# A scan and feed-forward kernel: five lead states on GpSimd, exps in two PSUM banks, and the order of the weight scale, signs and own fills

## The chip, the cores and the metric

The kernel runs on the eight cores of one Trainium2 chip, as one program with different inputs. Nothing is exchanged between cores. The time is the device time in microseconds (us) of the slowest core. An engine works through its own queue in order, and semaphores order the engines against each other.

## What is computed

Four sequences of 1024 rows with 512 channels pass through a selective scan with 16 states a channel, and then through two layers with ternary weights and quantised inputs, each block with a residual:

```python
x = x + attn(layernorm(x))        # the selective scan
x = x + ffn(layernorm(x))         # two ternary "bitlinear" layers, gelu between

# attn
x_dbl = einsum('bld,ed->ble', x, W_xproj)       # 64 for delta, 16 for B, 16 for C
delta = softplus(einsum('blr,dr->bld', dlt, W_dt) + b_dt)
A = -exp(A_log)
h = exp(delta * A) * h + delta * B * u          # along the sequence, per channel and state
y = sum over states of h * C
return y + x * D_param

# ffn
gamma = mean(abs(w))
w_hat = sign(round(w / (gamma + eps))) * gamma
```

## The kernel before

Each core has half a sequence of 512 rows as its own part. A core with a second half also needs the state that the first half leaves, so every core first works through a *lead* part, the 512 rows before its own, in reversed order (zeros where there are none). Of the lead only the final state is wanted. It is the sum over the rows of (B x delta x u) times exp(A x the sum of deltas), so no scan is needed: for each of the 16 states n and 4 channel groups a, 64 steps, VectorE multiplies a 128x512 product by a 128x512 exp and adds up along the row (L1235, L1238), which gives one column of `hst`.

**Two ways to the product.** For the states of `LEAD_DIAG` PE makes it in PSUM as a *fill* (`by_diagonal`, L891): eight matmul rows for D times u transposed (`dut`) against diagonals of B that GpSimd builds, one set of four for a state (`diagonal`, L482). PE has three banks for it in the lead stage (`LEAD_FILLS`). For the last `N_DIRECT` states GpSimd multiplies delta x u by B directly (`direct`, L496); B comes through DRAM, broadcast to all partitions in `b_wide`, which lies over `hh`. The exps of the first kind go into a ring of eight buffers in `w` (`decay`, L648). Those of the second kind go into a single PSUM bank, `fill[3]`, so each waits until the step before it of this kind is done (`decay_direct`, L656). `POOL_STEPS` says which of the 64 steps are of the second kind.

**What goes on beside it.** An order written out by hand (`AT`) puts other work between the 64 steps, each entry on its engine's queue ahead of (on PE behind) the step of that number. The own part's chain goes through it: transposes (`own_ut`, L828), their copies (`evac_ut`, L601), the product with `wx` (`make_dc`, L835), B transposed (`make_bt`, L843), z (`make_z`, L853), softplus in pieces (`abs_z` L621, `exp_z` L625, `one_plus` L1124, `correction` L463 on GpSimd, `positive` L1137, `log_z` L633, `add_ln` L1144), delta x u (`du`, L474 on GpSimd) and its transposes (`own_dut`, L874, `evac_dut`, L642). So does the scale of the first four weight pieces: sums of magnitudes (`magnitudes`, L1160 on VectorE for pieces 0, 1, 3, L597 on ScalarE for piece 2), gamma (a matmul at L970 behind PE's step 40, four small operations from L1165 on at VectorE's step 49), rounding on GpSimd (`round_weights`, L301), and the signs, of pieces 0 and 2 on ScalarE (L306) and of 1 and 3 in two passes on VectorE (L311, L313). SP may load C over such a piece (`cb`) once its signs are made.

**The prelude** ahead of step 0 has the layer norms, the lead's own z and softplus on all engines, and the running sums of delta (`dsum`, L1155). VectorE has two magnitude sums there (pieces 0 and 1).

**The own stage** follows. VectorE scans (L1264) 64 combinations of state and group, the last ones in halves, each from `hst`; `da` are its exps from ScalarE, its input is a fill (by transposes of `bs`, L899, or by diagonals); GpSimd, and VectorE for every eighth, multiplies by C (L539, L1249), and PE adds up in `y` (`gather`, L917). `gather` of run r - 3 follows fill r. The D times u term is put into `y` first, 32 products (`skip`, L908), which in the kernel before stand on PE's queue ahead of own fill 0. The FFN stage follows from about 195 us on.

Of the kernel before, what the change touches and what calls it, by code (L numbers as in the profile page):

```python
# [11 lines left out]
P = 128  # L12
# [14 lines left out]
def build(nc, x_own, x_lead, wx_t, wdt_t, b_dt, a_log, d_param, w_pieces, out):  # L27
# [5 lines left out]
    ND = D // P  # L33
# [23 lines left out]
    N_DIRECT = 4  # L57
# [4 lines left out]
    POOL_STEPS = [4, 6, 9, 11, 14, 16, 19, 21, 25, 29, 33, 37, 41, 46, 51, 57]  # L62
    lead_steps = []
    made = [0, 0]
    for i in range(STEPS):
# [52 lines left out]
    with ExitStack() as ctx:  # L118
# [63 lines left out]
        b_wide = hh  # L182
# [7 lines left out]
        da_direct = fill[LEAD_FILLS]  # L190
# [192 lines left out]
        with nc.Block() as block:  # L383
            @block.sync
            def _(sp):
# [18 lines left out]
                sp.dma_start(b_wide[:, :, :].rearrange("p n t -> p (n t)"),  # L404
# [188 lines left out]
            def _(act):  # L593
# [5 lines left out]
                def evac_ut(c, g):  # L599
                    act.wait_ge(ut_full, c * ND + GROUPS[c][g][1])  # L600
                    nc.scalar.activation(ut[:, c, channels(c, g)], y[:, channels(c, g)], ACT.Copy).then_inc(ut_ready, 1)  # L601

                def evac_dc(c):
# [8 lines left out]
                    nc.scalar.activation(dc[0:ONE, :], (fill[3] if c == LEAD else y[:, 0])[0:ONE, :], ACT.Copy).then_inc(dc_ready, 1)  # L612
# [37 lines left out]
                def decay_direct(k, a, n):  # L650

                    if k == 0:
                        act.wait_ge(z_ready, ND)
                    else:
                        act.wait_ge(step_done, step_of_direct[k - 1] + 1)
                    nc.scalar.activation(da_direct, dsum[:, a, 0:CH], ACT.Exp, scale=neg_a[:, a, n:n + 1]).then_inc(exp_ready, 1)  # L656

                def scale_b(m, t):

                    n = OWN_SCALED[m]  # L660
                    if t == 0:
                        if m >= BS:
# [157 lines left out]
            def _(pe):  # L820
                def own_ut(a):
# [3 lines left out]
                    if a == 2:  # L825
                        pe.wait_ge(dsum_ready, ND)
                    for t in range(NT):
                        i = nc.tensor.transpose(y[:, a, t * P:(t + 1) * P], work[OWN][:, t * D + a * P:t * D + (a + 1) * P], ident[:, :])  # L828
                    i.then_inc(ut_full, 1)

                def make_dc(c, a):
# [3 lines left out]
                    i = nc.tensor.matmul((fill[3] if c == LEAD else y[:, 0])[0:ONE, :], wx[:, a], ut[:, c, a],  # L835
# [584 lines left out]
```

## Time and profile before

| what | value |
|---|---|
| time, median of 3 runs | 266.48 us (266.27 to 266.52) |
| the profiled execution's own time | 266.09 us |
| its span, slowest core (core 0) | 264.3 us |
| spans of the eight cores | 260.6 to 264.3 us |
| mean granted TensorE clock by core | 0.974 to 0.987 |
| lead steps on VectorE, core 0 | 38.06 to 104.87 us |
| first own scan, core 0 | 107.82 us |
| last own product ends | near 195.5 us |

The page shows one execution on the slowest core. Times in the timeline are from the span's start. PE's matmuls are pipelined, so a row of eight with 1.06 us is followed by the next 0.88 us after its start. A VectorE step takes 0.69 us, and the next starts 0.61 us after it. The granted clock is 1.00 at 2.4 GHz and 0.50 at 1.2 GHz. A square bracket at the end of a timeline row gives the idle time before it and what ended it; "<-issue" names nothing that the profile shows.

### The profile page before, as it was taken

Reading aid. Unit: us, or ns where it says so; the run is one execution under the profiler, and the core shown is the slowest. Engines: PE = TensorE matmul, PEld = TensorE weight load, DVE = VectorE, ACT = ScalarE, POOL = GpSimd, SP = SyncE. Lnnn points to the kernel's source line nnn. Section 1 sums busy time; section 2 is a strip of 40 time slices with the busy share of each in tenths; the row PEclk is TensorE's granted clock in tenths of the full one; section 3 lists DMA queues with packets and bytes.
Section 4 is the critical chain, followed back from the end, with each engine's and each line's share of the span. In section 5 each row is a group of like instructions: output and inputs, shape, how many; then the busy total and the mean of one; then the engine's idle time right before and its main releaser. Section 6 shows DMA issues by size and latency. Waiting matters only on the chain. (4 is left out here: it accounts for less than half of the span.)

```text
span 264.3 us, 4571 instructions; the slowest of 8 cores (260.6 to 264.3 us)
## 1 busy us (share of the span) xinstructions
PE 230.7 (87%) x1584; PEld 180.8 (68%) x1584; DVE 222.8 (84%) x363; ACT 193.2 (73%) x311; POOL 170.8 (65%) x190
## 2 busy tenths in 40 slices
PE   6689679999689949779898898988899998899996
PEld 6438579779689939669777796875754444555575
DVE  2769998868799796699999999999999799879441
ACT  1149377789978979999697988988707899895310
POOL 4233887739959990499989999898387883040100
PEclk9999889999799977999999999999999999999999
DMA  7969500000000039996000000000000000000202
GB/s 164 278 249 330 149 1 2 6 0 4 0 1 2 0 105 300 310 312 247 1 0 2 1 2 0 0 2 1 2 1 0 0 2 1 0 2 0 79 10 72
DMA packets 4672, 17.47 MB, mean 66 GB/s; under 512 B 1237, under 2 KB 1493, under 8 KB 2986
## 3 DMA queue, kind: packets, MB, share of 16 engines
q1 hardware_dynamic: 4650, 17.18, 20.7%
q8 instruction: 13, 0.21, 0.3%
q14 instruction: 9, 0.07, 0.1%
HBM read 16.09 MB, written 1.09 MB: 65 GB/s over the span
## 5 line engine op out<-in xcount | busy, mean ns | idle before, releaser
L539 POOL TENSOR_TENSOR pp<-hh,cb 128x512 f32<-128x512 f32 (+1 forms) x62 | 73.5, 1215 | 18.7 <-DVE hh L1264 17.4
L648 ACT ACTIVATE w<-delta,neg_a 128x512 f32<-128x512 f32 x64 | 45.4, 713 | 9.4 <-DVE hh L1264 9.0
L917 PE MATMUL y<-ident,pp 128*128 128x128 f32 x256 | 42.0, 282 | 10.3 <-POOL pp L539 6.2
L891 PE MATMUL dbu<-dg,dut 128*128 128x128 f32 x320 | 44.0, 291 | 1.9 <-DVE w L1238 1.8
L891 PEld LDWEIGHTS dbu<-dg,dut 128*128 128x128 f32 x320 | 41.9, 207 | 4.4 <-issue 4.4
L1264 DVE TENSOR_TENSOR_SCAN hh<-w,hst,aux 128x512 f32<-128x512 f32 (+1 forms) x40 | 42.8, 1099 | 0.8 <-POOL pp L539 0.5
L917 PEld LDWEIGHTS y<-ident,pp 128*128 128x128 f32 x256 | 27.9, 141 | 20.2 <-POOL pp L539 17.6
L1264 DVE TENSOR_TENSOR_SCAN hh<-w,hst,dbu 128x512 f32<-128x512 f32 (+1 forms) x32 | 36.8, 1189 | 2.9 <-PE dbu L899 2.9
L665 ACT ACTIVATE bs<-dut,bt 128x512 f32<-128x512 f32 x48 | 33.7, 708 | 0.0
L891 PE MATMUL aux<-dg,dut 128*128 128x128 f32 x192 | 27.6, 290 | 6.7 <-POOL dg L482 4.0
L648 ACT ACTIVATE w<-dsum,neg_a 128x512 f32<-128x512 f32 x48 | 31.8, 709 | 0.4 <-DVE dsum L1155 0.4
L891 PEld LDWEIGHTS aux<-dg,dut 128*128 128x128 f32 x192 | 25.3, 204 | 8.3 <-POOL dg L482 4.5
L1004 PE MATMUL y<-w,delta 128*128 128x512 f16 x128 | 29.4, 379 | 1.5 <-DVE delta L1325 1.5
L482 POOL TENSOR_TENSOR dg<-ident,bt 128x512 f32<-128x512 f32 x16 | 18.7, 1168 | 14.2 <-PE dbu L891 9.1
L1238 DVE SCALAR_TENSOR_TENSOR w<-w,dbu 128x512 f32<-128x512 f32 x32 | 21.4, 683 | 6.7 <-PE dbu L891 5.4
L1052 PE MATMUL aux<-w,cb 128*128 128x512 f16 (+1 forms) x128 | 26.8, 353 | 0.0
L1004 PEld LDWEIGHTS y<-w,delta 128*128 128x128 f16 x128 | 12.3, 98 | 15.2 <-DVE delta L1325 2.5
L496 POOL TENSOR_TENSOR pp<-work_lead,hh 128x512 f32<-128x512 f32 x16 | 20.2, 1279 | 0.0
L1052 PEld LDWEIGHTS aux<-w,cb 128*128 128x128 f16 x128 | 12.5, 98 | 9.0
L656 ACT ACTIVATE aux<-dsum,neg_a 128x512 f32<-128x512 f32 x16 | 11.0, 685 | 8.6 <-DVE pp L1235 8.6
L899 PE MATMUL aux<-ident,bs 128*128 128x128 f32 x104 | 16.6, 274 | 0.6 <-DVE hh L1264 0.6
L782 ACT ACTIVATE cb<-y 128x512 f16<-128x512 f32 x12 | 7.0, 592 | 10.9 <-PE y L1035 10.9
(179 smaller groups left out, 424.2 us busy)
## 6 DMA issues: line engine op xcount, KB each, us to landing
cb<-in_w_pieces SPq DMA_DIRECT2D x4, 1024.0 KB, 10.4
cb<-c_dram SPq DMA_DIRECT2D x4, 1024.0 KB, 8.2
xl<-in_x_lead SPq DMA_DIRECT2D x4, 256.0 KB, 4.1
xo<-in_x_own SPq DMA_DIRECT2D x2, 512.0 KB, 9.6
hh<-b_dram SPq DMA_DIRECT2D x1, 1024.0 KB, 7.4
work_lead<-in_w_pieces SPq DMA_DIRECT2D x1, 1024.0 KB, 10.7
dsum<-in_w_pieces SPq DMA_DIRECT2D x1, 1024.0 KB, 13.9
xl<-in_w_pieces SPq DMA_DIRECT2D x1, 1024.0 KB, 16.8
```

The lines of the kernel that those rows point to most:

```text
L482: nc.gpsimd.tensor_tensor(dg[:, j % 2], ident[:, :].unsqueeze(1).to_broadcast([P, NT, P]), bt[:, c, :, n:n + 1].to_broadcast([P, NT, P]), ...
L496: nc.gpsimd.tensor_tensor(pp[:, k % 4], work[LEAD][:, a * CH:(a + 1) * CH], b_wide[:, n - DIRECT[0]], ALU.mult).then_inc(direct_done, 1)
L539: nc.gpsimd.tensor_tensor(pp[:, r % 4, lo:hi], hh[:, r % 4, lo:hi], cb[:, n // per, n % per * CH + lo:n % per * CH + hi], ALU.mult).then_i ...
L648: nc.scalar.activation(da[:, g % DA], source, ACT.Exp, scale=neg_a[:, a, n:n + 1]).then_inc(exp_ready, 1)
L665: nc.scalar.activation(bs[:, m % BS, t * D:(t + 1) * D], dut[:, OWN, t], ACT.Copy, scale=bt[:, OWN, t, n:n + 1]).then_inc(bs_ready, 1)
L891: i = nc.tensor.matmul(fill[bank_of(f)][:, t * P:(t + 1) * P], dut[:, c, t, a * P:(a + 1) * P], dg[:, j % 2, t], start=True, stop=True)
L899: i = nc.tensor.transpose(fill[bank_of(f)][:, t * P:(t + 1) * P], bs[:, m % BS, t * D + a * P:t * D + (a + 1) * P], ident[:, :])
L917: i = nc.tensor.matmul(y[:, t, a * P:(a + 1) * P], pp[:, r % 4, t * P:(t + 1) * P], ident[:, :], is_transpose=True, start=False, stop=(s = ...
L1004: m = nc.tensor.matmul(zb[:, k], part[:, i, a * P:(a + 1) * P], w1[:, a, k * 512:(k + 1) * 512], start=(v == 0 and a == 0), stop=(v == 1 a ...
L1052: m = nc.tensor.matmul(acc[:, cols], part[:, i % 2, q * P:(q + 1) * P], w2[:, q, cols], start=(k == 0 and v == 0 and a == 0), stop=(k == H ...
L1238: nc.vector.scalar_tensor_tensor(da[:, i % DA], da[:, i % DA], 1.0, fill[bank_of(k)], ALU.mult, ALU.mult, accum_out=hst[:, s:s + 1]).then_ ...
L1264: nc.vector.tensor_tensor_scan(hh[:, r % 4, lo:hi], da[:, (STEPS + s) % DA, lo:hi], fill[bank_of(fill_of_own[r])][:, lo:hi], hst[:, s:s + ...
```

## The change

- GpSimd makes the products of five states instead of four, 20 instead of 16; PE makes 44 fills instead of 48 and GpSimd one diagonal set fewer. Nine of the 20 come within the first 21 steps.
- In these 21 steps the exps of every second GpSimd step go to the bank `y[:, 3]`, the others to `fill[3]`, so each waits for the step of its kind before last. The own part's transposes then use the banks 0 and 1 twice (groups 2 and 3 wait for the first copy), its product with `wx` goes to bank 2, z of groups 2 and 3 wait for gamma and for the last exp in bank 3.
- `b_wide` lies over the last five rows of `bs` instead of `hh`; ScalarE's second set of scaled B waits for all 20 products.
- VectorE's magnitude sums stand at steps 6, 10 and 14 (before: prelude, ahead of step 0, and step 7). PE's gamma matmul stands behind step 15 and no longer waits for the own z, and VectorE's part at step 17.
- Rounding stands at steps 22, 26, 55, 60 (before 55, 56, 58, 61), signs at 26, 30, 59, 63 (before 62, 56, 62, 62).
- Own transposes start one step earlier, and the first copy of them three steps.
- `skip` stands behind own fill 3 instead of ahead of own fill 0.

```diff
-    N_DIRECT = 4
+    N_DIRECT = 5
...
-    POOL_STEPS = [4, 6, 9, 11, 14, 16, 19, 21, 25, 29, 33, 37, 41, 46, 51, 57]
+    POOL_STEPS = [4, 6, 8, 10, 12, 14, 16, 18, 20, 24, 28, 32, 36, 40, 43, 46, 50, 54, 57, 60]
+    OWN_Z_STEP = 21
...
-        pe_ut0=3, pe_ut1=4, pe_ut2=4, pe_ut3=7, pe_dc0=9, pe_dc1=10, pe_dc2=10, pe_dc3=12, pe_bt=14, pe_z0=17, pe_z1=19,
-        pe_z2=20, pe_z3=21, pe_gamma=40, pe_dut0=52, pe_dut1=53,
-        dve_r0=23, dve_z0=29, dve_r1=30, dve_z1=38, dve_gamma=49,
-        act_lead_dut0=0, act_lead_dut1=0, act_lead_dut2=3, act_lead_dut3=4, act_ut0=8, act_ut1=9, act_dc=14, act_bt=16,
+        pe_ut0=2, pe_ut1=3, pe_ut2=6, pe_ut3=7, pe_dc0=9, pe_dc1=10, pe_dc2=10, pe_dc3=12, pe_bt=14, pe_z0=17, pe_z1=19,
+        pe_z2=20, pe_z3=OWN_Z_STEP, pe_gamma=15, pe_dut0=52, pe_dut1=53,
+        dve_r0=23, dve_z0=29, dve_r1=30, dve_z1=38, dve_gamma=17,
+        act_lead_dut0=0, act_lead_dut1=0, act_lead_dut2=3, act_lead_dut3=4, act_ut0=5, act_ut1=9, act_dc=14, act_bt=16,
         act_z0=22, act_e0=24, act_z1=28, act_e1=29, act_ln=39, act_dut0=58, act_dut1=60,
-        abs1=0, abs3=7, round0=55, round1=56, round2=58, round3=61, sign1=56, sign0=62, sign2=62, sign3=62,
+        abs0=6, abs1=10, abs3=14, round0=22, round1=26, round2=55, round3=60, sign0=26, sign1=30, sign2=59, sign3=63,
         corr0=31, corr1=35, du0=44, du1=51, ln0=39, ln1=45,
...
-        b_wide = hh
+        b_wide = bs[:, :, :].rearrange("p r f -> p (r f)").rearrange("p (n t) -> p n t", t=CH)[:, BS * NT - N_DIRECT:BS * NT, :]
...
-        da_direct = fill[LEAD_FILLS]
+        da_direct = [y[:, 3] if k % 2 and step < OWN_Z_STEP else fill[LEAD_FILLS] for k, step in enumerate(POOL_STEPS)]
+        last_in_y = max(step for k, step in enumerate(POOL_STEPS) if k % 2 and step < OWN_Z_STEP)
+        direct_before = [None if k < 2 else (k - 2 if POOL_STEPS[k] < OWN_Z_STEP else k - 1) for k in range(len(POOL_STEPS))]
...
                 def decay_direct(k, a, n):
 
-                    if k == 0:
+                    if direct_before[k] is None:
                         act.wait_ge(z_ready, ND)
                     else:
-                        act.wait_ge(step_done, step_of_direct[k - 1] + 1)
-                    nc.scalar.activation(da_direct, dsum[:, a, 0:CH], ACT.Exp, scale=neg_a[:, a, n:n + 1]).then_inc(exp_ready, 1)
+                        act.wait_ge(step_done, step_of_direct[direct_before[k]] + 1)
+                    nc.scalar.activation(da_direct[k], dsum[:, a, 0:CH], ACT.Exp, scale=neg_a[:, a, n:n + 1]).then_inc(exp_ready, 1)
...
                 def scale_b(m, t):
 
                     n = OWN_SCALED[m]
                     if t == 0:
+                        if m == 1:
+                            act.wait_ge(direct_done, len(BY_POOL))
...
                     pe.wait_ge(dut_ready, ND)
-                    if a == 2:
-                        pe.wait_ge(dsum_ready, ND)
+                    if a >= 2:
+
+                        pe.wait_ge(ut_ready, ND + 1)
                     for t in range(NT):
-                        i = nc.tensor.transpose(y[:, a, t * P:(t + 1) * P], work[OWN][:, t * D + a * P:t * D + (a + 1) * P], ident[:, :])
+                        i = nc.tensor.transpose(y[:, a % 2, t * P:(t + 1) * P], work[OWN][:, t * D + a * P:t * D + (a + 1) * P], ident[:, :])
...
                         pe.wait_ge(bt_ready, 2)
+                    if c == OWN and a == 2:
+                        pe.wait_ge(gam_ready, 1)
+                    if c == OWN and a == 3:
+                        pe.wait_ge(step_done, last_in_y + 1)
...
                         pe.wait_ge(abs_dve, len(ABS_BY_DVE))
                         pe.wait_ge(abs_act, len(ABS_BY_ACT))
-                        pe.wait_ge(z_ready, ND + PAIRS)
-                        nc.tensor.matmul(y[:, 3, 0:CG], ones[:, 0:P], wsum[:, 0:CG], start=True, stop=True).then_inc(gam_psum, 1)
-
-
-                pe.wait_ge(gam_ready, 1)
-                pe.wait_ge(dut_ready, ND + PAIRS)
-                skip()
+                        pe.wait_ge(dc_ready, 2)
+                        nc.tensor.matmul(y[:, 2, 0:CG], ones[:, 0:P], wsum[:, 0:CG], start=True, stop=True).then_inc(gam_psum, 1)
+
...
                 for r in range(SECOND + EARLY + 2):
                     make_fill(r)
+                    if r == BEHIND:
+                        pe.wait_ge(dut_ready, ND + PAIRS)
+                        skip()
                     if r >= BEHIND:
                         gather(r - BEHIND)
...
-                magnitudes(ABS_BY_DVE[0])
                 dve.wait_ge(const_ready, 6)
```

## Rows read from the trace of the kernel before

**Rows 1.** the page: busy time of each engine, its share of the span, instructions.
```profile
PE 230.7 (87%) x1584; PEld 180.8 (68%) x1584; DVE 222.8 (84%) x363; ACT 193.2 (73%) x311; POOL 170.8 (65%) x190
```

**Rows 2.** window 112.5 to 195 us: busy PE, PEld, DVE, ACT, POOL, then PEclk, DMA share, GB/s.
```profile
112.50:195.00 82.50, 73.15 (x578) 62.22 (x577) 81.42 (x87) 67.97 (x108) 73.96 (x64) 1.00 0.14 45
```

**Rows 3.** timeline (start, duration, engine, line, out<-in) of the prelude, ScalarE and VectorE.
```profile
19.55 2.28 DVE L1160 TENSOR_REDUCE wsum<-cb 128x1 f32<-128x2048 f32 x1
...
20.44 0.63 ACT L625 ACTIVATE work_lead<-delta 128x512 f32<-128x512 f32 x1
...
33.13 1.32 ACT L648 ACTIVATE w<-dsum,neg_a 128x512 f32<-128x512 f32 x2
...
35.88 2.26 DVE L1160 TENSOR_REDUCE wsum<-cb 128x1 f32<-128x2048 f32 x1
```

**Rows 4.** window 48 to 60 us, then timeline of PE, and VectorE's step 22.
```profile
48.00:60.00 12.00, 12.00 (x82) 9.58 (x81) 8.43 (x27) 10.75 (x18) 5.44 (x6) 1.00 0.01 3
...
53.49 1.05 PE L891 MATMUL dbu<-dg,dut 128*128 128x128 f32 x8
...
54.38 1.02 PE L853 MATMUL y<-dc,wdt 128*128 128x512 f32 x2
...
59.01 0.69 DVE L1238 SCALAR_TENSOR_TENSOR w<-w,aux 128x512 f32<-128x512 f32 x1 [1.31 <-PE aux L891]
```

**Rows 5.** GpSimd from 59.5 to 99.2 us: window, then groups by line (busy, mean ns | idle before).
```profile
59.50:99.20 39.70, 35.84 (x22) 0.92 0.07 19
...
L482 POOL TENSOR_TENSOR dg<-ident,bt 128x512 f32<-128x512 f32 x7 | 9.2, 1313 | 6.0 <-PE dbu L891 6.0
L496 POOL TENSOR_TENSOR pp<-work_lead,hh 128x512 f32<-128x512 f32 x7 | 8.9, 1278 | 0.0
L301 POOL TENSOR_SCALAR cb<-cb,inv_gam 128x2048 f32<-128x2048 f32 x4 | 8.8, 2210 | 0.0
...
L474 POOL TENSOR_TENSOR xl<-delta,ut 128x1024 f32<-128x1024 f32 x2 | 4.7, 2362 | 1.4 <-DVE delta L1144 1.4
```

**Rows 6.** the lead stage by line: duration ns min/median/max, then groups of VectorE, then two steps.
```profile
L482 POOL TENSOR_TENSOR dg<-ident,bt x10: 1037/1050/2047, 40.2 to 95.7; 128x512 f32<-128x512 f32 x10
...
L301 POOL TENSOR_SCALAR cb<-cb,inv_gam x4: 1966/1969/2937, 87.6 to 97.1; 128x2048 f32<-128x2048 f32 x4
...
L311 DVE TENSOR_SCALAR w<-cb x2: 1222/1756/2291, 91.6 to 101.7; 128x2048 f16<-128x2048 f32 x2
...
L313 DVE TENSOR_SCALAR w<-w x2: 698/1524/2351, 93.9 to 103.0; 128x2048 f16<-128x2048 f16 x2
...
L1144 DVE TENSOR_TENSOR delta<-delta,xl 128x1024 f32<-128x1024 f32 x2 | 2.4, 1220 | 0.0
...
L1124 DVE TENSOR_SCALAR dut<-xl 128x1024 f32<-128x1024 f32 x2 | 1.7, 851 | 0.1
...
84.50 0.16 DVE L1165 TENSOR_REDUCE gsum<-y 128x1 f32<-128x4 f32 x1
...
97.39 0.68 DVE L1238 SCALAR_TENSOR_TENSOR w<-w,dbu 128x512 f32<-128x512 f32 x1
...
98.00 0.68 DVE L1238 SCALAR_TENSOR_TENSOR w<-w,dbu 128x512 f32<-128x512 f32 x1
```

**Rows 7.** two windows after stretches without PE work (columns as in Rows 2), and PE's row.
```profile
68.53:72.00 3.47, 3.47 (x16) 3.47 (x17) 2.37 (x8) 2.83 (x5) 3.47 (x3) 0.51 0.00 0
97.21:102.50 5.29, 5.29 (x25) 5.29 (x25) 3.56 (x11) 5.29 (x9) 1.90 (x1) 0.50 0.91 265
...
97.21 2.08 PE L891 MATMUL aux<-dg,dut 128*128 128x128 f32 x8 [3.96 <-POOL dg L482]
```

**Rows 8.** timeline of the start of the own stage, PE and VectorE.
```profile
103.51 3.74 PE L908 MATMUL y<-skip_dg,ut 128*128 128x128 f32 x32
...
107.82 2.45 DVE L1264 TENSOR_TENSOR_SCAN hh<-w,hst,dbu 128x512 f32<-128x512 f32 x2 [2.94 <-PE dbu L899]
...
112.53 2.43 DVE L1264 TENSOR_TENSOR_SCAN hh<-w,hst,dbu 128x512 f32<-128x512 f32 x2
```

More of the change, by code:

```diff
@@ L403, in _ @@
                 sp.wait_ge(b_stored, 16)
-                sp.dma_start(b_wide[:, :, :].rearrange("p n t -> p (n t)"),
+                sp.dma_start(b_wide.rearrange("p n t -> p (n t)"),
                              b_dram.rearrange("n t -> (n t)").partition_broadcast(P)).then_inc(b_wide_in, 16)
@@ L600, in evac_ut @@
                     act.wait_ge(ut_full, c * ND + GROUPS[c][g][1])
-                    nc.scalar.activation(ut[:, c, channels(c, g)], y[:, channels(c, g)], ACT.Copy).then_inc(ut_ready, 1)
+                    banks = channels(c, g) if c == LEAD else slice(0, 2)
+                    nc.scalar.activation(ut[:, c, channels(c, g)], y[:, banks], ACT.Copy).then_inc(ut_ready, 1)
                 def evac_dc(c):
@@ L611, in evac_dc @@
                         act.wait_ge(id_ready, 4)
-                    nc.scalar.activation(dc[0:ONE, :], (fill[3] if c == LEAD else y[:, 0])[0:ONE, :], ACT.Copy).then_inc(dc_ready, 1)
+                    nc.scalar.activation(dc[0:ONE, :], (fill[3] if c == LEAD else y[:, 2])[0:ONE, :], ACT.Copy).then_inc(dc_ready, 1)
                 def evac_bt(c):
@@ L834, in make_dc @@
                     pe.wait_ge(ut_ready, a + 1 if c == LEAD else ND + a // 2 + 1)
-                    i = nc.tensor.matmul((fill[3] if c == LEAD else y[:, 0])[0:ONE, :], wx[:, a], ut[:, c, a],
+                    if c == OWN and a == 0:
+                        pe.wait_ge(dsum_ready, ND)
+                    i = nc.tensor.matmul((fill[3] if c == LEAD else y[:, 2])[0:ONE, :], wx[:, a], ut[:, c, a],
                                          start=(a == 0), stop=(a == ND - 1))
@@ L941, in _ @@
                 i.then_inc(ones_full, 1)
-                keep_warm(y[:, ND - 1], WARM_DELTA)
+                keep_warm(y[:, 0], WARM_DELTA)
                 lead_dut(0)
@@ L1207, in _ @@
                 for i, ((n, a), pool_turn, k) in enumerate(lead_steps):
-                    for j in ABS_BY_DVE[1:]:
+                    for j in ABS_BY_DVE:
                         if i == AT[f"abs{j}"]:
@@ L1211, in _ @@
                     if i == AT["dve_gamma"]:
-                        gamma(0, y[:, 3, 0:CG])
+                        gamma(0, y[:, 2, 0:CG])
                     for j in range(CG):
@@ L1234, in _ @@
                     if pool_turn:
-                        nc.vector.scalar_tensor_tensor(pp[:, k % 4], pp[:, k % 4], 1.0, da_direct,
+                        nc.vector.scalar_tensor_tensor(pp[:, k % 4], pp[:, k % 4], 1.0, da_direct[k],
                                                        ALU.mult, ALU.mult, accum_out=hst[:, s:s + 1]).then_inc(step_done, 1)
```

## Prediction, made before the changed kernel ran

> **What bounds the kernel now.** I read the page's head first: VectorE, PE and GpSimd are each busy for much of the span, so the shares decide nothing [rows 1]. The profiled execution's span of 264.3 us and its own time of 266.09 us stand 1.8 us apart, and the median is 0.4 us above that time. I work out a shift in the span and put it on the median.
>
> The busy time by stretch shows what follows the lead stage: from 112.5 to 195 us VectorE works 81.42 of 82.5 us [rows 2], and the one large wait of its scans, 2.94 us, is ahead of the first [rows 8]. So whatever moves the fifth own scan (scan 4, at 112.53 us) should move the end by as much. The question is how early that scan can come. The change works only ahead of it, and from 195 us on the FFN stage is the same code.
>
> Ahead of it, each stretch has another bound. In the prelude (to 38 us) VectorE's queue is the last to arrive: step 0 stands behind a magnitude reduction at 35.88 us [rows 3]. From 48 to 60 us PE is busy without a gap and VectorE waits for fills [rows 4]. From 59.5 to 99.2 us GpSimd works 35.84 of 39.7 us [rows 5]. Its last rounding starts at 97.1 us and ends at 99.1, and VectorE's last steps with one sign pass follow [rows 6].
>
> **Prelude.** Two of three magnitude reductions leave it. The second, 2.26 us, lies directly ahead of step 0, whose exp is ready near 34 us: 2.26 us gained. The first ran from 19.55 to 21.83 us, while exp_z of group 1, which the second one_plus needs, ended at 21.07 us [rows 3]. VectorE can take the first one_plus up to 2.28 us sooner, but then waits for group 1. The gain lies between 1.15 us (21.07 against the 22.2 us at which that one_plus started) and 2.28 us; I take 1.15, since the queue keeps its order behind it. Step 0 starts near 34.65 us instead of 38.06. The broadcast of B, now to bs, is a quarter larger; its first user is GpSimd's product for step 4, queued behind four du. I take it as hidden by the prelude; without that cover the first products would come a quarter of its landing time later.
>
> **Steps 0 to 22.** VectorE's first 14 steps cost 0.61 us apart (8.5 us), the three reductions, now at steps 6, 10 and 14, 3 x 2.26 = 6.8 us [rows 3, 6]. About 2 us go to waits: step 2 still needs fill 2 behind the last transposed D times u, and own_ut one step earlier makes ScalarE wait at step 5 for two transposes before its 1.0 us copy, in front of exp 5. The third reduction so ends at 34.65 + 8.5 + 6.8 + 2 = 51.9 us. PE takes 0.88 us a fill and as much for each delta or z product [rows 4]. It runs out of work near 48.1 us, and then the gamma product at step 15 makes it wait for that third reduction: 3.8 us. Behind it stand fills 17, 19, 21, 22 and four z products, 7.0 us at full clock. The bank y[:, 3] for exps takes nothing away: nine pairs come early, where they save PE one fill (0.88 us) of fourteen.
>
> The clock matters here. PE idle for 3.96 us is followed by 5.3 us at a granted clock of 0.50 (1.2 GHz, half of 2.4), eight products taking 2.08 us instead of 1.06; an earlier gap, near 67 us, by 3.5 us at 0.51 [rows 4, 7]. After a 3.8 us wait I expect 3.5 us at the lower level, which costs 1.8 us (none to 2.6). Step 22 comes at 51.9 + 0.3 + 7.0 + 1.8 = 61.0 us, where it was 59.0 [rows 4]: the prelude's 3.4 us go to the reductions and to PE's wait, with 0 to 3 us on top.
>
> **Steps 23 to 63.** VectorE alone: 41 steps x 0.61 = 25.0; two one_plus 1.7; positive and add_ln four times 1.22 = 4.9; signs 1 and 3 at 1.22 + 0.70 each = 3.8 [rows 6]. That is 35.4 us, to 96.4. GpSimd's queue is longer. Its roundings 0 and 1 now start once gamma is there, at 54.6 us (step 17, and four small operations like that of 0.16 us) [rows 6], where GpSimd used to wait for PE, to build a diagonal. From there it has 4 roundings x 1.97, 11 products x 1.28, 7 diagonals x 1.05, and two corrections and two du at 2.36 each, in all 38.8 us [rows 5, 6]. Added to these are its waits: 39.7 - 35.84 = 3.9 us of before, which I take as 4.0, since own correction 1 now also waits for the sign pass at step 30, queued ahead of one_plus; and 1.5 us of collisions with VectorE (before: diagonals 1.31 us on average instead of 1.05 over seven, roundings 2.21 instead of 1.97 over four, 2.8 us together, of which the signs at step 56 caused a part that goes). The last product, queued behind rounding 3 at step 60, ends at 54.6 + 38.8 + 4.0 + 1.5 = 98.9 us. VectorE then has steps 60 to 62, sign pass 3 and step 63: 1.8 + 1.9 + 0.7 = 4.4 us. The lead stage ends at 103.3 us; before, 104.9. From the other side: before ended GpSimd's list at 99.1, and the part behind 60 us gains three products and loses one diagonal and one rounding, + 3.8 - 1.05 - 1.97 = + 0.8 us. The two ways differ by 1 us. So four more products and one state fewer for PE give 1.6 us, as they load the engine that is last.
>
> SP's queue: the loads of C wait for signs, 0 and 1 now early, 3 as late as before, so the last four weight loads are issued near 102 instead of 104 us. ScalarE holds the own scaling of B behind its exp of step 60, which waits for step 57; I place its end at 102.4 us, beside step 62. Its new wait for all twenty products has them finished by 99 us and costs nothing; if they were late, own exps would wait behind it.
>
> **Own start.** D times u is 32 products, 3.6 us, and stood ahead of own fill 0; the first scan then came at 107.82 with 2.94 us of idleness [rows 8]. Now fills 0 to 3 go first. Fill 1 needs step 63. PE has been idle from about 98 to 102.4 us, so I expect 1.2 GHz, 0.88 us a fill instead of 0.44: fills 1 to 3 end at 106.0. Then the skip products, 3.6 to 4.2 us, gather 0 and fill 4, 0.44 us each: 111.0 us. Four scans cover 4.7 us of this and VectorE waits some 2.5 us before scan 4. That scan was at 112.53 [rows 8]. The shift is - 1.5 us; with PE at 2.4 GHz it is - 3.1, with a longer low stretch (5.3 us) - 1.0. The stall at scan 0 goes, and the one at scan 4 is what comes late next.
>
> Sum: prelude - 3.4, steps 0 to 22 + 5.4 (step 22 at + 2.0), steps 23 to 63 - 3.6 (end at - 1.6), own start + 0.1 to scan 4: - 1.5 us, rounded with the faster bound to - 1.6. On 266.48 this is 264.9 us.
>
> **Rivals.** Faster: PE keeps 2.4 GHz through both gaps, and GpSimd waits less than before. Step 22 then comes at 59.2, GpSimd's corrections come 1 us sooner, and with - 3.1 us at the own start instead of - 1.5 and that 1 us, scan 4 is at 108.4: - 4.1 us, 262.4. For it: the gap at gamma is only my estimate. Against it: the long gap of before ended at half clock [rows 7].
>
> Slower: GpSimd's queue meets VectorE's passes. At 91.6 us the pair of passes took 2.29 + 2.35 us with GpSimd at work, against 1.22 + 0.70 at 102 us, and one rounding 2.94 against 1.97 [rows 6]. Sign pass 1 at step 30 is now in the middle of GpSimd's work, and one_plus, correction 1, du 1 and the last products follow it in turn. At the dear price it adds 2.7 us there, plus one rounding (1.0) and one diagonal (up to 1.0, less the 0.5 in my sum) later: 4.2 us on the chain, scan 4 at 115.2, + 2.7 us, 269.2. It decides from 1.5 us of extra GpSimd time. Against it: while VectorE is in that pass, GpSimd has little to do but diagonal 6, as correction 1 waits for VectorE. The Trainium skill ("SBUF — State Buffer", section "Who interferes with whom") says that a VectorE pass in a two-port mode and a GpSimd instruction exclude each other for the whole instruction; by that rule the spread signs would pay the dear price wherever GpSimd is not idle, which is this rival, and the trace agrees at 91.6 us.
>
> No change: the exchange of bound ends within 0.5 us of zero, GpSimd's chain 1 to 1.5 us longer than summed.
>
> **How the numbers follow.** Forecast (- 0.6 to - 2.8) 0.46; faster rival 0.17; slower rival 0.23; no change 0.14. A measurement of this kernel tells about 0.2% (0.53 us) from no change: faster 0.63, same 0.14, slower 0.23. The range leaves out the far halves of both rivals: 261.4 to 268.0.
>
> **What would show it.** Step 0 near 34.7; PE idle over 3 us ahead of gamma and a granted clock of 0.5 after it; step 22 near 61; GpSimd without long waits from 55 to 99 us and VectorE waiting for its last two products; skip products directly behind fill 3, an idle VectorE before scan 4 near 111 us. I am wrong if PE is not held at step 15, if GpSimd ends before 96 us, or if the own stage has a new wait that takes up the shift.

## The result, and the profile after

The changed kernel takes 268.1 us (median of 12 runs, 267.13 to 269.68) against 265.93 us for the kernel before on the same chip: a ratio of 1.0077 with a 95% interval of 1.0061 to 1.0093. It is slower by 2.2 us between the medians (2.0 by the ratio); 264.9 us, 1.6 us faster, was predicted. One execution each of experiments 2, 3 and 6 took 271 to 273 us, with the cores of one die at a lower clock; the ratios leave these out and the medians do not, which moves a median by at most 0.14 us.

The page of the profiled execution, span and engines:

```profile
span 267.4 us, 4507 instructions; the slowest of 8 cores (263.9 to 267.4 us)
PE 229.5 (86%) x1552; PEld 178.6 (67%) x1552; DVE 222.3 (83%) x363; ACT 192.6 (72%) x311; POOL 172.6 (65%) x193
```

Against [rows 1], GpSimd works 1.8 us more and PE 1.2 us less. The counts show the edit: GpSimd has four products more and one diagonal less (193 for 190 instructions), PE four fills of eight less (1552 for 1584). Shares again decide nothing. The slowest core is another one than before (6 instead of 0), so I compare milestones over all eight cores: the starts of VectorE's lead steps and own scans in the timelines, medians of the eight.

| milestone (us) | before | after | shift | predicted for core 0 |
|---|---|---|---|---|
| step 0 | 37.5 | 34.8 | - 2.7 | - 3.4 |
| step 22 | 58.5 | 62.3 | + 3.8 | + 2.0 |
| step 56 | 95.5 | 96.0 | + 0.5 | |
| end of step 63 | 104.0 | 105.4 | + 1.4 | - 1.6 |
| first own scan | 106.5 | 106.3 | - 0.2 | |
| own scan 4 | 111.2 | 113.4 | + 2.2 | - 1.5 |
| time | 265.93 | 268.1 | + 2.2 | - 1.6 |

These are single executions, and the same code varies: the lead stage of experiment 1, which is that of the changed kernel, reaches its milestones 0.3 to 0.9 us sooner. The changed kernel's profiled execution took 269.19 us, 1.1 us above the median, and its slowest core is the worst case: on core 0, for which the forecast was made, step 22 came 2.7 us later than before, the lead end 0.2 us sooner, and scan 4 at the same 112.5 us.

In the timeline of the kernel after (VectorE and PE, first half of the lead stage) the front looks as it was worked out, but the part behind gamma is longer:

```profile
34.72 0.66 DVE L1249 SCALAR_TENSOR_TENSOR w<-w,dbu 128x512 f32<-128x512 f32 x1
...
49.92 2.28 DVE L1172 TENSOR_REDUCE wsum<-cb 128x1 f32<-128x2048 f32 x1
...
52.25 0.59 PE L983 MATMUL y<-wsum,ones 128*128 128x4 f32 x2 [3.29 <-DVE wsum L1172]
52.70 2.06 PE L904 MATMUL dbu<-dg,dut 128*128 128x128 f32 x8
...
58.28 0.69 DVE L1249 SCALAR_TENSOR_TENSOR w<-w,aux 128x512 f32<-128x512 f32 x1 [2.11 <-PE aux L904]
...
62.99 0.69 DVE L1249 SCALAR_TENSOR_TENSOR w<-w,dbu 128x512 f32<-128x512 f32 x1 [1.05 <-PE dbu L904]
```

Step 0 is at 34.72 us. The third magnitude sum ends at 52.2 us (51.9 predicted), and PE's gamma product (L983) waits 3.29 us for it. The fill behind it takes 2.06 us instead of 1.06. Step 19 (58.28) and step 22 (62.99) wait for PE; the latter answers to the 59.01 of [rows 4].

Windows of the kernel after, with the columns of [rows 2] and [rows 7]:

```profile
48.00:52.25 4.25, 0.96 (x9) 0.77 (x7) 4.25 (x10) 2.67 (x5) 2.50 (x2) 0.96 0.03 8
52.25:58.60 6.35, 6.35 (x21) 5.02 (x22) 3.94 (x15) 2.56 (x4) 2.25 (x2) 0.50 0.00 0
54.70:102.10 47.40, 40.65 (x284) 36.46 (x283) 35.98 (x94) 36.05 (x51) 38.94 (x26) 0.89 0.16 48
102.90:106.70 3.80, 0.00 (x0) 0.00 (x0) 3.77 (x9) 3.80 (x8) 0.00 (x0) 0.98 0.54 224
106.75:110.10 3.35, 3.35 (x17) 3.35 (x18) 2.17 (x4) 3.35 (x6) 0.68 (x1) 0.52 0.46 142
110.10:113.70 3.60, 3.60 (x35) 3.60 (x34) 2.69 (x3) 3.60 (x7) 3.60 (x4) 1.00 1.04 291
117.00:195.00 78.00, 68.37 (x546) 58.91 (x545) 77.24 (x81) 67.61 (x110) 67.39 (x58) 1.00 0.12 38
```

The second row is the low clock behind the gamma wait, on core 6: 6.35 us at 0.50. Core 6 is not typical here. PE waits 3.29 us at gamma on every core, but the clock stays low for some 6.8 us on cores 4, 6 and 7 only and for 3.4 us on the other five; step 22 comes at 62.9 to 63.0 us on the three and at 60.7 to 62.3 us on the five. Core 0:

```profile
53.00:56.40 3.40, 3.40 (x12) 2.37 (x12) 2.92 (x12) 2.53 (x4) 1.50 (x1) 0.51 0.00 0
```

Back to core 6: the third row is GpSimd's list from gamma to its last product: it works 38.94 of 47.4 us. The fourth is PE without work ahead of the own stage (3.8 us), the fifth the first own fills at 0.52, the sixth D times u. In the last row VectorE works 77.24 of 78.0 us: the own stage behind scan 4 has no new wait, as in [rows 2].

What GpSimd waited for from 54.7 to 102.1 us (total, times, longest):

```profile
POOL cb L304 <- DVE inv_gam L1183: 4.0, 1, 4.0
POOL dut L466 <- DVE dut L1136: 3.0, 1, 3.0
POOL dg L485 <- PE aux L904: 2.6, 2, 1.6
POOL xl L477 <- DVE delta L1156: 1.7, 1, 1.7
POOL dg L485 <- PE dbu L904: 1.0, 1, 1.0
```

The 4.0 us for gamma lie ahead of its list. The other four rows are 8.3 us, where 4.0 had been put into the sum. Core 6 waits the longest; the eight cores wait 5.7 to 8.3 us, with a median of 6.6. The 3.0 us for one_plus are there on every core; what differs is the wait for PE (1.1 to 3.6 us).

Two places of the kernel after where VectorE and GpSimd meet:

```profile
70.83 1.22 DVE L314 TENSOR_SCALAR w<-cb 128x2048 f16<-128x2048 f32 x1
...
72.08 0.69 DVE L316 TENSOR_SCALAR w<-w 128x2048 f16<-128x2048 f16 x1
...
86.73 2.20 DVE L1156 TENSOR_TENSOR delta<-delta,xl 128x1024 f32<-128x1024 f32 x1
...
87.80 2.25 POOL L499 TENSOR_TENSOR pp<-work_lead,bs 128x512 f32<-128x512 f32 x1
```

The spread sign pass 1 takes 1.22 + 0.69 us and meets nothing, against 2.29 + 2.35 us in [rows 6]. The collision is elsewhere: an add_ln of 2.20 us instead of 1.22, and beside it a product of 2.25 us instead of 1.28. "SBUF — State Buffer" of the Trainium skill ("Who interferes with whom") says that a VectorE instruction with two inputs in SBUF contends with one of GpSimd that reads SBUF; this pair agrees. The times fit one waiting for the other in turn: a product ends near 87.8 us, add_ln ends 1.1 us behind it at 88.93, and the next product, begun at 87.80, ends 1.1 us behind that.

The start of the own stage after, which answers to [rows 8]:

```profile
106.75 1.97 PE L912 MATMUL dbu<-ident,bs 128*128 128x128 f32 x8 [3.86 <-ACT bs L671]
...
108.00 2.45 DVE L1275 TENSOR_TENSOR_SCAN hh<-w,hst,dbu 128x512 f32<-128x512 f32 x2 [1.18 <-PE dbu L912]
...
110.09 3.74 PE L921 MATMUL y<-skip_dg,ut 128*128 128x128 f32 x32
...
114.80 2.45 DVE L1275 TENSOR_TENSOR_SCAN hh<-w,hst,dbu 128x512 f32<-128x512 f32 x2 [2.00 <-ACT w L652]
```

Own fills 0 and 1 take 1.97 us for eight transposes instead of 1.04, D times u follows from 110.09 us on, and scan 4 stands behind it at 114.80 us. Its bracket names ScalarE, but the exp that it needs ended at 112.2 us; it was own fill 4, at 114.1 us behind D times u, that came last.

### The profile page after: what moved, and what is told of

Its sections match the earlier page's. It is cut to its first block and busy times, and to the rows that moved or that the text cites. A ratio compares the mean times of both kernels' runs of the same rounds, so it can differ in the third digit from the quotient of the medians.

```text
span 267.4 us, 4507 instructions; the slowest of 8 cores (263.9 to 267.4 us)
## 1 busy us (share of the span) xinstructions
PE 229.5 (86%) x1552; PEld 178.6 (67%) x1552; DVE 222.3 (83%) x363; ACT 192.6 (72%) x311; POOL 172.6 (65%) x193
## 3 DMA queue, kind: packets, MB, share of 16 engines
HBM read 16.36 MB, written 1.09 MB: 65 GB/s over the span
## 5 line engine op out<-in xcount | busy, mean ns | idle before, releaser
L904 PE MATMUL dbu<-dg,dut 128*128 128x128 f32 x304 | 42.6, 289 | 6.1 <-DVE w L1249 6.0
L904 PEld LDWEIGHTS dbu<-dg,dut 128*128 128x128 f32 x304 | 39.3, 203 | 8.9 <-issue 6.7
L652 ACT ACTIVATE w<-dsum,neg_a 128x512 f32<-128x512 f32 x44 | 29.6, 710 | 0.9 <-DVE dsum L1167 0.9
L499 POOL TENSOR_TENSOR pp<-work_lead,bs 128x512 f32<-128x512 f32 x20 | 26.1, 1320 | 2.6 <-DVE pp L1246 2.6
L1249 DVE SCALAR_TENSOR_TENSOR w<-w,dbu 128x512 f32<-128x512 f32 x30 | 20.3, 682 | 7.5 <-PE dbu L904 5.9
L904 PE MATMUL aux<-dg,dut 128*128 128x128 f32 x176 | 25.1, 289 | 0.6 <-DVE w L1249 0.6
L904 PEld LDWEIGHTS aux<-dg,dut 128*128 128x128 f32 x176 | 23.3, 205 | 2.3 <-issue 2.3
L485 POOL TENSOR_TENSOR dg<-ident,bt 128x512 f32<-128x512 f32 x15 | 15.9, 1059 | 6.5 <-ACT bt L620 2.9
L912 PE MATMUL aux<-ident,bs 128*128 128x128 f32 x104 | 17.3, 284 | 0.6 <-DVE hh L1275 0.6
L912 PE MATMUL dbu<-ident,bs 128*128 128x128 f32 x88 | 14.3, 287 | 3.9 <-ACT bs L671 3.9
```

Of the source, the lines that this page charges most:

```text
L485: nc.gpsimd.tensor_tensor(dg[:, j % 2], ident[:, :].unsqueeze(1).to_broadcast([P, NT, P]), bt[:, c, :, n:n + 1].to_broadcast([P, NT, P]), ...
L499: nc.gpsimd.tensor_tensor(pp[:, k % 4], work[LEAD][:, a * CH:(a + 1) * CH], b_wide[:, n - DIRECT[0]], ALU.mult).then_inc(direct_done, 1)
L652: nc.scalar.activation(da[:, g % DA], source, ACT.Exp, scale=neg_a[:, a, n:n + 1]).then_inc(exp_ready, 1)
L904: i = nc.tensor.matmul(fill[bank_of(f)][:, t * P:(t + 1) * P], dut[:, c, t, a * P:(a + 1) * P], dg[:, j % 2, t], start=True, stop=True)
L912: i = nc.tensor.transpose(fill[bank_of(f)][:, t * P:(t + 1) * P], bs[:, m % BS, t * D + a * P:t * D + (a + 1) * P], ident[:, :])
L1249: nc.vector.scalar_tensor_tensor(da[:, i % DA], da[:, i % DA], 1.0, fill[bank_of(k)], ALU.mult, ALU.mult, accum_out=hst[:, s:s + 1]).then_ ...
```

## The experiments

All times are medians of runs beside runs of the kernel before, 265.75 to 266.0 us in these sets. "Lead end" is the end of step 63, a median over the cores.

**1. D times u back ahead of own fill 0, the rest of the change kept.**

```diff
+                pe.wait_ge(dut_ready, ND + PAIRS)
+                skip()
                 for r in range(SECOND + EARLY + 2):
                     make_fill(r)
-                    if r == BEHIND:
-                        pe.wait_ge(dut_ready, ND + PAIRS)
-                        skip()
```

> The changed kernel with D times u back ahead of own fill 0, the rest of the change kept. Theory P (the placement costs: PE meets it and the first own fills at 1.2 GHz, and the four scans cannot cover 3.7 us of products): the time falls by 0.5 to 1.0 us, and own scan 4 comes 7.0 to 7.6 us after the last lead step instead of 7.9 to 9.0. Theory F (all of the loss comes from the front, PE held at gamma): the new place is neutral or saves up to 1 us, so this kernel is as slow as the changed one or slower by up to 1 us.

Measured: 265.22 us, ratio 0.998 (0.9964 to 0.9995). The lead stage is within 0.9 us of that of the changed kernel at each milestone. Scan 4 comes 5.6 us after the lead end instead of 8.0. So the new place costs 2.9 us by the time and 2.4 us by scan 4 after the lead end, more than either theory gave it: more than the whole loss. PE of this kernel, timeline:

```profile
100.95 3.74 PE L921 MATMUL y<-skip_dg,ut 128*128 128x128 f32 x32
...
104.98 1.09 PE L912 MATMUL dbu<-ident,bs 128*128 128x128 f32 x8 [0.29 <-ACT bs L671]
```

The products run from 100.95 us, while ScalarE still scales B for own fill 0. They cost nothing there, and the fills behind them run at full speed after 0.29 us of waiting.

**2. The same edit alone on the kernel before.**

```diff
-                pe.wait_ge(gam_ready, 1)
-                pe.wait_ge(dut_ready, ND + PAIRS)
-                skip()
...
                 for r in range(SECOND + EARLY + 2):
                     make_fill(r)
+                    if r == BEHIND:
+                        pe.wait_ge(gam_ready, 1)
+                        pe.wait_ge(dut_ready, ND + PAIRS)
+                        skip()
```

> The kernel before with one part of the change alone: D times u behind own fill 3 instead of ahead of own fill 0. Theory P (the products filled a gap of PE, and in the new place stand in front of own fill 4): in the kernel before PE had no idle gap there, so it should lose less than the changed kernel did by it, between 1 us gained and 1.5 us lost; own scan 4 comes 6 to 8.5 us after the last lead step. Rival: the place costs its 2.9 us wherever it is put, then 2.5 to 3 us slower than before.

Measured: 263.63 us, ratio 0.9914 (0.9898 to 0.993). It saves 2.2 us, twice the most that was expected for it, so the expectation missed, and its rival with it. Both signs are real: the same edit saves 2.2 us in one kernel and costs 2.9 in the other. PE:

```profile
102.38 1.45 PE L891 MATMUL aux<-dg,dut 128*128 128x128 f32 x8
...
103.67 1.26 PE L899 MATMUL dbu<-ident,bs 128*128 128x128 f32 x8
...
105.81 3.74 PE L908 MATMUL y<-skip_dg,ut 128*128 128x128 f32 x32
```

PE comes from the last lead fill straight to own fill 0 with no bracket (on two of the eight cores there is a gap of 1.2 us), and the products are covered by four scans. Scan 4 follows the lead end by 5.76 us instead of 7.6.

**3. PE kept at work in the gap ahead of own fill 0.**

```diff
+                pe.wait_ge(dut_ready, ND + PAIRS)
+                keep_warm(y[:, 0], 30)
                 for r in range(SECOND + EARLY + 2):
```

> The changed kernel with 30 idle transposes (about 3.4 us of PE work) ahead of own fill 0, once the last copy has freed the bank; the place of D times u stays behind fill 3. It separates the clock from the place. If the clock is most of the 2.9 us that the place costs: own fills at 2.4 GHz, scan 4 about 6 to 6.5 us after the last lead step, and the time falls by 1.5 to 2 us from the changed kernel. If the place is most of it (3.7 us of products that nothing covers): scan 4 gains under 1 us, and the time under 1 us.

Measured: 266.13 us, ratio 1.0007 (0.9993 to 1.0021), 2.0 us below the changed kernel, as expected if the clock is most of it. PE:

```profile
102.00 3.44 PE L294 MATMUL y<-ident 128*128 128x128 f32 x30
...
106.03 1.09 PE L912 MATMUL dbu<-ident,bs 128*128 128x128 f32 x8 [0.59 <-ACT bs L671]
106.96 1.04 PE L912 MATMUL aux<-ident,bs 128*128 128x128 f32 x8
107.84 3.74 PE L921 MATMUL y<-skip_dg,ut 128*128 128x128 f32 x32
```

Two fills take 1.09 us and the next two 1.04, the granted clock is 1.00 on all eight cores, and scan 4 follows the lead end by 6.4 us instead of 8.0. So 1.6 of the 2.4 us at scan 4 that the place costs are the clock. The remaining 0.9 us are the place as such: D times u, which could have run in the gap, runs behind fill 3.

**4. The gamma product behind PE's step 19.**

```diff
-        pe_z2=20, pe_z3=OWN_Z_STEP, pe_gamma=15, pe_dut0=52, pe_dut1=53,
+        pe_z2=20, pe_z3=OWN_Z_STEP, pe_gamma=19, pe_dut0=52, pe_dut1=53,
```

> The changed kernel with the gamma product behind PE's step 19 instead of 15, so that two fills and two z products run while VectorE makes the third magnitude sum. Theory F (the wait at gamma and the low clock after it set the end): step 22 comes near 59 us instead of 62, and the time falls by 1.5 to 3 us. Rival G (GpSimd's queue behind it is the bound whatever PE does in front): step 22 comes earlier but the last lead step moves by less than 0.5 us, and so does the time.

Measured: 266.4 us, ratio 1.0029 (1.0017 to 1.0041), 1.7 us below the changed kernel. Step 22 comes at 58.4 us instead of 62.3, 3.8 us sooner. At step 30 only 1.7 us of that are left, and 1.2 at the lead end. Theory F gave the right time, yet two thirds of the gain in front are absorbed, though less than G said. In the trace of experiment 6, which has the same front, VectorE now waits for an exp behind ScalarE's sign pass (0.9 us) and for GpSimd's correction (1.0 us). The comparison with the kernel before says more: step 22 is back where it was there (58.5 us), and the lead end is at 104.2 us against 104.0. So steps 23 to 63 gain nothing, where the forecast had 3.6 us.

**5. The gamma wait kept, with transposes ahead of it.**

```diff
                         pe.wait_ge(dc_ready, 2)
+                        keep_warm(y[:, 2], 32)
                         pe.wait_ge(abs_dve, len(ABS_BY_DVE))
                         pe.wait_ge(abs_act, len(ABS_BY_ACT))
```

(The wait for dc_ready moves ahead of the other two.)

> The changed kernel with 32 idle transposes of the identity (about 3.6 us of PE work) ahead of the wait for the magnitude sums; no order is changed and the wait stays. It separates the granted clock from the wait. If the clock is the larger part: the granted clock stays 1.00 from 52 to 59 us, step 22 comes 2.5 to 3.5 us sooner, near 59.5 us, and the time falls nearly as much as with the later gamma product. If the wait itself is the larger part: step 22 gains less than 1 us. Rival G as above: the end moves by less than 0.5 us.

Measured: 266.76 us, ratio 1.0039 (1.0026 to 1.0052). PE:

```profile
49.34 3.66 PE L294 MATMUL y<-ident 128*128 128x128 f32 x32
...
52.84 0.35 PE L984 MATMUL y<-wsum,ones 128*128 128x4 f32 x2
53.04 1.14 PE L904 MATMUL dbu<-dg,dut 128*128 128x128 f32 x8
...
55.77 1.88 PE L866 MATMUL y<-dc,wdt 128*128 128x512 f32 x4
```

Fills and z products at 1.05 and 0.94 us each, where they took 1.9 us. Step 22 comes 2.2 us sooner (60.1) than in the changed kernel. With experiment 4's 3.8 us, the low clock is 2.2 us of the loss in front, and PE's standing order the other 1.6. That lies between the two expectations, so neither the clock nor the wait is all of it. The granted clock is 1.00 from 49 to 60 us on all eight cores. At the end 1.3 us remain.

**6. Experiments 1 and 4 together.**

> Both edits: gamma product behind step 19, and D times u ahead of own fill 0. If theories P and F both hold, the gains add up: 2 to 4 us below the changed kernel, which is 0 to 2 us below the kernel before. If G holds, it is equal to the skip edit alone.

Measured: 264.18 us, ratio 0.9944 (0.9925 to 0.9962): 3.9 us below the changed kernel, where the two alone gave 2.9 and 1.7. They add up, but for 0.7 us, which is within what the medians leave open. Experiments 7 to 12 start from this version; 10 to 12 put D times u back behind fill 3.

**7. Sign pass 1 at step 32 instead of 30.**

```diff
-        abs0=6, abs1=10, abs3=14, round0=22, round1=26, round2=55, round3=60, sign0=26, sign1=30, sign2=59, sign3=63,
+        abs0=6, abs1=10, abs3=14, round0=22, round1=26, round2=55, round3=60, sign0=26, sign1=32, sign2=59, sign3=63,
```

> The version with gamma behind step 19 and D times u first, and sign pass 1 at VectorE's step 32 instead of 30, so that one_plus of pair 1 no longer stands behind it and GpSimd's correction 1 need not wait 2.5 us. Theory G (GpSimd's chain from gamma on sets the end of the lead stage): the last lead step comes 1 to 2 us sooner and so does the end, 262.5 to 263.5 us. Rival: GpSimd's wait is made up elsewhere (products wait for the same steps) and nothing moves beyond 0.4 us.

Measured: 265.21 us, ratio 0.9974 (0.9957 to 0.9991), 1.0 us above its base. The expectation missed. VectorE and GpSimd, core 0:

```profile
69.47 2.36 POOL L466 TENSOR_TENSOR dut<-xl,dut 128x1024 f32<-128x1024 f32 x1 [0.63 <-DVE dut L1136]
...
70.53 2.38 DVE L314 TENSOR_SCALAR w<-cb 128x2048 f16<-128x2048 f32 x1
...
71.79 2.25 POOL L499 TENSOR_TENSOR pp<-work_lead,bs 128x512 f32<-128x512 f32 x1
...
72.95 1.64 DVE L316 TENSOR_SCALAR w<-w 128x2048 f16<-128x2048 f16 x1
...
81.72 2.36 POOL L477 TENSOR_TENSOR xl<-delta,ut 128x1024 f32<-128x1024 f32 x1 [3.76 <-DVE delta L1156]
```

GpSimd's wait ahead of the correction is down from 2.5 to 0.63 us, as meant. But the sign passes now run beside a product: 2.38 + 1.64 us instead of 1.55 + 0.69 in experiment 6, the product 2.25. GpSimd waits again at du, 3.76 us instead of 1.3. Its idle stretch had kept the sign passes cheap. The lead end came 0.7 us later.

**8. Four states by GpSimd instead of five.**

```diff
-    N_DIRECT = 5
+    N_DIRECT = 4
...
-    POOL_STEPS = [4, 6, 8, 10, 12, 14, 16, 18, 20, 24, 28, 32, 36, 40, 43, 46, 50, 54, 57, 60]
+    POOL_STEPS = [4, 6, 8, 10, 12, 14, 16, 18, 20, 25, 30, 35, 41, 46, 51, 57]
```

> The same version with four states by GpSimd instead of five: 16 products, nine of them still up front, seven spread to step 57, and 48 fills. Theory G: GpSimd, the last to end, loses four products (5.1 us) and gets one diagonal (1.05 us) more, so the last lead step comes 1 to 3 us sooner and the fifth state was a loss. Rival: PE's four fills (3.5 us) and the banks bind as much, so that it is equal within 0.5 us, or slower where the fifth state earned its place.

Measured: 263.87 us, ratio 0.9922 (0.9905 to 0.9938), which is equal to its base within the noise: the rival came true. The lead end comes 0.9 us sooner, less than G's first figure, and scan 4 only 0.1 us: PE has more lead fills, so D times u starts later, and scan 4 follows the lead end by 6.5 us instead of 5.6.

**9. Roundings and signs where the kernel before has them, with five states.**

```diff
-        abs0=6, abs1=10, abs3=14, round0=22, round1=26, round2=55, round3=60, sign0=26, sign1=30, sign2=59, sign3=63,
+        abs0=6, abs1=10, abs3=14, round0=55, round1=56, round2=58, round3=61, sign0=62, sign1=56, sign2=62, sign3=62,
```

> The version with five states, gamma behind step 19 and D times u first, and roundings and signs 0 to 3 where the kernel before has them (55, 56, 58, 61; 62, 56, 62, 62), so that their spread alone is undone. Theory G: two roundings (3.9 us) leave an idle stretch of GpSimd (4.0 us ahead of them) and go to its last, busiest stretch, and sign pass 1 collides again: the last lead step comes 2 to 5 us later, and so does the end, 266 to 269 us. Rival: VectorE and PE set the end; then GpSimd's two roundings move at no cost and it stays within 0.5 us of 264.2 us.

Measured: 264.1 us, ratio 0.9923 (0.9895 to 0.9951). Theory G falls in this form: the lead end comes 2.0 us sooner (102.2 instead of 104.2), not later. Step 30 is at 66.4 instead of 70.8 us, since the early roundings stood ahead of GpSimd's correction and the sign pass ahead of one_plus. The end stays where it was, but not because VectorE and PE set it, as the rival had it. Scan 4 comes 7.7 us after the lead end, since own fill 0 waits for ScalarE; core 0:

```profile
99.09 3.74 PE L921 MATMUL y<-skip_dg,ut 128*128 128x128 f32 x32
...
103.97 1.09 PE L912 MATMUL dbu<-ident,bs 128*128 128x128 f32 x8 [1.14 <-ACT bs L671]
```

D times u is done, and PE then waits 1.14 us for scaled B. ScalarE starts to scale B at 101.37 us on this core, against 101.57 us in experiment 6, because both its sign passes (3.88 us) now stand just ahead of it.

**10. Four states and D times u behind fill 3.** Experiment 8's kernel with `skip` as in the change.

> The four-state version with D times u behind own fill 3. In the four-state version PE works without a gap up to the products, so the place should pay as it did in the kernel before. Rule by the gap (if PE is busy up to the own fills, the later place saves time; if it is idle there, it costs): scan 4 comes 5.8 us after the last lead step instead of 6.5, and the time falls by 0.5 to 0.8 us, to about 263.2 us, unless four fewer microseconds of PE work open a gap ahead of own fill 0; then scan 4 comes over 7 us after it and the time rises by 1 us or more. Rival (the later place is right in itself): 2 us saved.

Measured: 262.73 us, ratio 0.9884 (0.9856 to 0.9911), the fastest version, 1.2% below the kernel before. It is 1.1 us below experiment 8, more than the rule's 0.5 to 0.8 and less than the rival's 2. PE:

```profile
101.43 1.06 PE L904 MATMUL aux<-dg,dut 128*128 128x128 f32 x8
...
103.81 1.09 PE L912 MATMUL dbu<-ident,bs 128*128 128x128 f32 x8 [1.32 <-ACT bs L671]
105.02 1.06 PE L912 MATMUL aux<-ident,bs 128*128 128x128 f32 x8
105.92 3.74 PE L921 MATMUL y<-skip_dg,ut 128*128 128x128 f32 x32
```

A gap of 1.32 us is there (1.27 to 1.33 us on the eight cores), but the clock does not fall on any (1.09 us for eight transposes).

**11 and 12. Signs late and D times u behind fill 3, with five states and with four.**

> Five states, gamma behind step 19, roundings and signs where the kernel before has them, and D times u behind own fill 3. By the gap rule PE is busy up to the own fills here (its products follow the lead fills without a pause in the version with the products first), so the late place pays: scan 4 comes 5.8 us after the last lead step instead of 7.7, near 108.0 us, and the time falls by 1.5 to 2 us to 262.2 to 262.8 us. Rival: the gap opens once the products are gone, PE falls to 1.2 GHz, scan 4 comes 7.5 us or more after it and nothing is gained.

> As the last, with four states by GpSimd instead of five. What is left of the change is nine products up front over two banks, the magnitude sums out of the prelude, the early own copies, and the late place of D times u. Theory G: a shorter list for GpSimd brings the last lead step 0.5 to 1 us sooner than with five, so 261.5 to 262.5 us. Rival: with the signs late GpSimd has idle time again in the middle and the fifth state is neutral or a gain; then it is equal to the last or up to 1 us slower.

Measured: 266.54 us (ratio 1.0023, 1.001 to 1.0036) with five states, 263.86 us (0.9924, 0.9912 to 0.9935) with four. The first had been expected at 262.2 to 262.8; its rival came true. The second missed as well: 261.5 to 262.5 us had been expected, with a lead end 0.5 to 1 us sooner than with five states, and it came 1.5 us later; its rival (equal to the five-state kernel or slower) fails too. PE of the five-state kernel:

```profile
103.67 1.97 PE L912 MATMUL dbu<-ident,bs 128*128 128x128 f32 x8 [4.49 <-ACT bs L671]
...
105.43 1.91 PE L912 MATMUL aux<-ident,bs 128*128 128x128 f32 x8
...
107.14 4.78 PE L921 MATMUL y<-skip_dg,ut 128*128 128x128 f32 x32
```

Without D times u a gap of 4.49 us is open, the fills take 1.97 and 1.91 us and D times u 4.78. The mistake was to read the gap from a kernel in which the products themselves filled it. With four states ScalarE has B scaled at 100.9 us, before PE needs it, and scan 4 follows the lead end by 5.76 us.

One comparison across the experiments matters for the whole change. The kernel before with the late place alone takes 263.63 us (experiment 2); with the rest of the change on top, but with gamma behind step 19, four states and late roundings, it takes 263.86 (experiment 12), and with early roundings 262.73 (experiment 10). So of the 1.2% that the fastest version gains, 0.86% come from this one edit, and the rest is not clear of the noise (the intervals of experiments 2 and 10 overlap).

Four pairs that differ by this edit alone, and one in which transposes fill the gap as well:

| kernel with D times u first | gap of PE ahead of own fill 0, late place | time, first to late |
|---|---|---|
| before | none on six cores | 265.82 to 263.63 |
| four states | 1.32 us | 263.87 to 262.73 |
| after | 3.86 us | 265.22 to 268.1 |
| after, filled by transposes | 0.59 us | 265.22 to 266.13 |
| five states, signs late | 4.49 us | 264.1 to 266.54 |

## Why the prediction was wrong

**What set the end.** Right: whatever moves scan 4 moves the end. Over the kernel before, the changed one and these twelve, scan 4 lies between 108.4 and 113.4 us and the time is 153.6 to 155.0 us above it. The spread of 1.4 us says how closely one follows the other.

**The terms side by side**, forecast and measured over the eight cores:

| term (us) | forecast | measured |
|---|---|---|
| prelude | - 3.4 | - 2.7 |
| steps 0 to 22 | + 5.4 | + 6.5 |
| steps 23 to 63 | - 3.6 | - 2.4 |
| own start, to scan 4 | + 0.1 | + 0.8 |
| sum | - 1.5 | + 2.2 |

All four terms missed in the same direction, by 0.7 to 1.2 us. A single execution leaves up to 0.9 us open in each, so the experiments have to say which of them was wrong in kind.

**Prelude.** Right in kind, 2.7 us over the cores against 3.4.

**Steps 0 to 22.** PE held at gamma, and the low clock after it, came as worked out: third sum at 52.2 us against 51.9, a wait of 3.3 against 3.8. The low stretch, put at 3.5 us with 1.8 us lost, lasted 3.4 us on five cores and some 6.8 us on three, and experiment 5 gives 2.2 us lost: mis-sized on the three, and within the forecast's 0 to 2.6. From PE's release at gamma to step 22 the forecast had 9.1 us; it took 9.1 to 9.3 us on the five cores and 10.3 to 10.7 on the three. The rest is the release itself, which came at 51.5 to 53.1 us. Step 22 came 3.8 us later than before instead of 2.0.

**Steps 23 to 63.** The failed step. The sum for GpSimd was 38.8 us of work, 1.5 of collisions and 4.0 of waits, from 54.6 to 98.9 us. Its work was 38.9 us in all, so almost no collision beyond one product. Its waits were 8.3 us on core 6: 3.6 for PE's fills, most of it late after gamma; 3.0 for one_plus behind sign pass 1; 1.7 for add_ln. The last product ended at 102.0 us there and at 100.6 us in the median of the cores, whose waits were 6.6 us. I had taken the waits of the kernel before as the measure of the new ones, while the change puts PE's wait and a sign pass in front of exactly these. The lead end moved by + 1.4 us instead of - 1.6. Two experiments show that this is more than the delay handed on from gamma. With step 22 back in its old place, steps 23 to 63 take as long as before instead of 3.6 us less (experiment 4). And the roundings and signs, whose early places the forecast took as work moved into idle time, cost 2.0 us at the lead end of the kernel of experiment 6 (experiment 9). With four states they cost nothing: 103.3 us early (experiment 8) and 103.4 late (experiment 12). That GpSimd's list sets the end was right only in part: VectorE's own order and GpSimd's wait for each other in turn. That is how I read experiments 7 and 9, which went against theory G; no run separates the two.

**Own start.** The number was nearly right (7.7 us from lead end to scan 4 predicted, 8.0 measured), the gap, the low clock and the wait before scan 4 too. But its meaning was missed. The prediction counted the lost stall at scan 0 against the new one at scan 4 and called it even; it never asked what D times u would do in its old place with the rest of the change. There PE would have been idle, and 2.9 us were to be had (experiment 1). As a term of the sum this step was off by 0.7 us at most; as a choice in the change it is worth more than the whole loss.

**Rivals.** The slower rival had the right sign, and its time (269.2) is nearer than the forecast, but its mechanism did not happen: sign pass 1 met nothing. The collision that it describes shows where the pass was moved (experiment 7). That its time was nearer is luck. The faster rival needed PE at 2.4 GHz in both gaps; experiments 3 and 5 show what each is worth, 2.0 and 1.3 us.

**Why one edit has two signs.** ScalarE scales B for own fill 0 after its last lead exp, which waits for step 57 where the last GpSimd step is 60. With 20 products, PE has its last lead fills early and ScalarE is late; PE stands idle between them. ScalarE's sign passes of 1.99 us add to it: one stands ahead of these exps in the changed kernel (a gap of 3.86 us), both in the five-state kernel of experiment 11 (4.49 us). This is read from the traces; no run changed ScalarE's order alone. Left open: whether the fifth state could pay with its last step earlier, or with B scaled ahead of the last exps; neither was tried.

## What to carry to other kernels

Before a block of work is moved off one engine's queue, look at what the engine does in its place once all the other edits are in: here the work that filled a gap was free and kept TensorE's clock, and taken away it cost twice, in its own time later and in the clock. When a change adds waits, do not take the waiting time of the trace before as the measure; follow the new queue order of each engine that hands work to the busy one. Test the parts of a many-sided change one by one: here one of them alone gave 0.86%, and the best order of the rest brought it to 1.2%.

## What the runs showed of the hardware

A gap of PE of 3.29 us (gamma) or of 3.86 us (own start of the changed kernel) was followed by a granted clock of 0.5 on all eight cores, and so was the one of 4.49 us in experiment 11. A gap of 1.3 us (experiment 10) was not, on any core. In between it went both ways with the same work: the gap of 2.48 us near 65 us was followed by a low stretch on six of eight cores in the kernel before and on five in experiment 2. The gap of 2.29 us near 92 us in experiments 9 and 11 was followed by one on all sixteen cores, though not always at once: eight matmuls right behind it took 2.05 us on the slowest core of the one kernel and 1.13 on that of the other, where the clock fell 1.4 us later.

A low stretch lasted 3.4 us on some cores and some 6.8 us on others behind the same gap. Thirty transposes of the identity in the gap (3.4 us of work) held the clock at 1.00 on all eight cores, and so did 32 at gamma.

Where VectorE and GpSimd collide, both instructions come out long (add_ln 2.20 instead of 1.22 us, the product 2.25 instead of 1.28), as each waits for the one that the other engine is at.
